# The last stage of a Mamba and mixture-of-experts layer: the layer norm in groups beside the one-hot matmuls, and GpSimd in the work

## The edit

The putting back stays as it is, apart from one of VectorE's two one-hots, which GpSimd makes now with the same instruction. The layer norm is done by groups of eight batches (16 tiles), and the first three groups beside the putting back of later batches. Counted from 0: after the batches 8, 16 and 24 VectorE does the variance of the group before; after batches 11, 19 and 27 ScalarE does its logarithm and exponential on 16 columns; from the second batch after the variance on VectorE makes the offset and then two normalisations per batch, twelve of a group's 16, and ScalarE one per batch for four batches, the other four. A group has four chunks of two batches (four tiles, 512 columns). GpSimd adds each chunk to `X`, one per batch, from the batches 15, 23 and 31 on. Of the fourth group VectorE and ScalarE normalise eight tiles each; GpSimd adds its first and third chunk, VectorE the second and fourth. The first three groups are stored whole, the fourth by chunks of 256 KB. ScalarE loads the set of functions with both logarithm and exponential at the start. All loops over the batches are written out on every engine.

The diff, cut (left out are the same instructions with an index in place of a register, and names of semaphores):

```diff
-    PB = GB // 2
-    AT = GB
-    DE = EG // 2
-    AE = EG - DE
+    GT, CHUNKS = 2 * GB, GB // 2
+    AE = 2
+    ON_DVE, ON_POOL, ON_ACT = 0, 1, 2
...
+        def dve_tiles(g):
+            return 3 if g < G4 - 1 else 2
+        def tiles_of(g, chunk):
+            first = GT * g + 4 * chunk
+            return range(first, first + dve_tiles(g)), range(first + dve_tiles(g), first + 4)
+        def dve_count(g, chunk):
+            return 3 * CHUNKS * g + dve_tiles(g) * (chunk + 1)
+        def act_count(g, chunk):
+            return CHUNKS * g + (4 - dve_tiles(g)) * (chunk + 1)
...
-            def body(n, par):
+            for n in range(B):
                 pe.wait_ge(put_dve, n + 1)
+                pe.wait_ge(put_pool, n + 1)
                 pe.wait_ge(put_act, n + 1)
...
-            nc.scalar.preload_act_table_set(LOG)
+            def inverse(g):
+                act.wait_ge(var_ready, g + 1)
+                nc.scalar.activation(lnv[:, group(g)], part[:, 2, group(g)], ACT.Ln, scale=1.0 / P, bias=eps[:, 0:1]
+                                     ).then_inc(ln_ready, 1)
+                act.wait_ge(ln_ready, g + 1)
+                nc.scalar.activation(rstd[:, group(g)], lnv[:, group(g)], ACT.Exp, scale=-0.5).then_inc(r_ready, 1)
+            def norm(g, chunk):
+                act.wait_ge(shift_ready, g + 1)
+                for t in tiles_of(g, chunk)[1]:
+                    yt = Y[:, t // 2, t % 2, :]
+                    nc.scalar.activation(yt, yt, ACT.Identity, scale=rstd[:, t:t + 1], bias=shift[:, t:t + 1]).then_inc(n_act, 1)
+            nc.scalar.preload_act_table_set(LOG_EXP)
...
+            for n in range(B):
+                places(n)
+                g, i = (n - 11) // GB, (n - 11) % GB
+                if g >= 0:
+                    if i == 0:
+                        inverse(g)
+                    elif 1 <= i < 1 + CHUNKS:
+                        norm(g, i - 1)
+            inverse(G4 - 1)
+            for chunk in range(CHUNKS):
+                norm(G4 - 1, chunk)
+            act.wait_ge(n_act, act_count(G4 - 1, CHUNKS - 1))
...
-                for e in range(DE):
+            def places(n):
+                if n > 1:
                     dve.wait_ge(yp_ready, n - 1)
+                nc.vector.tensor_scalar(put[:, n % 2, ON_DVE, :], row_t[:], slot_ib[:, ON_DVE, n:n + 1],
+                                        slot_wb[:, ON_DVE, n:n + 1], ALU.is_equal, ALU.mult).then_inc(put_dve, 1)
+            def finish(n):
                 dve.wait_ge(yp_ready, n + 1)
+                nc.vector.tensor_tensor(Y[:, n:n + 1], yp[:, n % 2, 0:2 * DM].rearrange("p (c d) -> p c d", c=2), Y[:, n:n + 1],
+                                        ALU.add).then_inc(y_ready, 1)
+                if n + 2 < B:
+                    places(n + 2)
                 dve.wait_ge(y_ready, n + 1)
                 for h in range(2):
+                    nc.vector.bn_stats(st[:, 2 * n + h, :], Y[:, n, h, :]).then_inc(st_ready, 1)
+            def variance(g):
+                gs = group(g)
+                total, diff, var = (part[:, i, gs] for i in range(3))
+                dve.wait_ge(st_ready, GT * (g + 1))
+                nc.vector.tensor_tensor(diff, st[:, gs, 1], st[:, gs, 4], ALU.subtract).then_inc(sq_ready, 1)
+                nc.vector.tensor_tensor(var, st[:, gs, 2], st[:, gs, 5], ALU.add).then_inc(sq_ready, 1)
+                nc.vector.tensor_tensor(total, st[:, gs, 1], st[:, gs, 4], ALU.add).then_inc(sq_ready, 1)
+                dve.wait_ge(sq_ready, 5 * g + 3)
+                nc.vector.scalar_tensor_tensor(diff, diff, P / 4, diff, ALU.mult, ALU.mult).then_inc(sq_ready, 1)
+                dve.wait_ge(sq_ready, 5 * g + 4)
+                nc.vector.tensor_tensor(var, var, diff, ALU.add).then_inc(var_ready, 1)
+                nc.vector.tensor_scalar(mean[:, gs], total, 0.5, None, ALU.mult).then_inc(sq_ready, 1)
+            def offset(g):
+                gs = group(g)
+                dve.wait_ge(sq_ready, 5 * g + 5)
+                dve.wait_ge(r_ready, g + 1)
+                nc.vector.scalar_tensor_tensor(shift[:, gs], mean[:, gs], -1.0, rstd[:, gs], ALU.mult, ALU.mult
+                                               ).then_inc(shift_ready, 1)
+            def norm(t):
+                yt = Y[:, t // 2, t % 2, :]
+                nc.vector.tensor_scalar(yt, yt, mean[:, t:t + 1], rstd[:, t:t + 1], ALU.subtract, ALU.mult).then_inc(n_dve, 1)
+            def add(chunk):
+                g = G4 - 1
+                dve.wait_ge(n_dve, dve_count(g, chunk))
+                dve.wait_ge(n_act, act_count(g, chunk))
+                xv = chunk_of(Xb, g, chunk)
+                nc.vector.tensor_tensor(xv, xv, chunk_of(Y, g, chunk), ALU.add).then_inc(x_dve, 1)
+            mine = [t for g in range(G4) for chunk in range(CHUNKS) for t in tiles_of(g, chunk)[0]]
+            places(0)
+            places(1)
+            for n in range(B):
+                finish(n)
+                g, i = (n - GB) // GB, n % GB
+                if g >= 0:
+                    if i == 0:
+                        variance(g)
+                    elif i >= 2:
+                        if i == 2:
+                            offset(g)
+                        for t in mine[3 * CHUNKS * g + 2 * (i - 2):3 * CHUNKS * g + 2 * (i - 1)]:
+                            norm(t)
+            variance(G4 - 1)
+            offset(G4 - 1)
+            for chunk in range(CHUNKS):
+                for t in tiles_of(G4 - 1, chunk)[0]:
+                    norm(t)
+                if chunk == 2:
+                    add(1)
+            add(3)
...
-            with pool.Fori(0, G4) as g:
-                pool.wait_ge(n_dve, (2 * GB - AT) * g + 2 * PB)
-                xv = X[:, bass.ds(2 * GB * g, 2 * PB), :].rearrange("p (b c) d -> p b c d", c=2)
-                nc.gpsimd.tensor_tensor(xv, xv, Y[:, bass.ds(GB * g, PB)], ALU.add).then_inc(x_pool, 1)
+            def places(n):
+                if n > 1:
+                    pool.wait_ge(yp_ready, n - 1)
+                nc.gpsimd.tensor_scalar(put[:, n % 2, ON_POOL, :], row_t[:], slot_ib[:, ON_POOL, n:n + 1],
+                                        slot_wb[:, ON_POOL, n:n + 1], ALU.is_equal, ALU.mult).then_inc(put_pool, 1)
+            def add(g, chunk):
+                pool.wait_ge(n_dve, dve_count(g, chunk))
+                pool.wait_ge(n_act, act_count(g, chunk))
+                xv = chunk_of(Xb, g, chunk)
+                nc.gpsimd.tensor_tensor(xv, xv, chunk_of(Y, g, chunk), ALU.add).then_inc(x_pool, 1)
+            for n in range(B):
+                places(n)
+                g, i = (n - 15) // GB, (n - 15) % GB
+                if g >= 0 and i < CHUNKS:
+                    add(g, i)
+            for i in range(B - 15 - GB * (G4 - 2), CHUNKS):
+                add(G4 - 2, i)
+            add(G4 - 1, 0)
+            add(G4 - 1, 2)
...
-            with sp.Fori(0, G4) as g:
-                sp.wait_ge(x_dve, g + 1)
-                sp.wait_ge(x_pool, g + 1)
-                tiles = bass.ds(2 * GB * g, 2 * GB)
+            def store(tiles):
                 sp.dma_start(out_v[:, tiles, :], X[:, tiles, :]).then_inc(stored, 16)
-            sp.wait_ge(stored, 16 * G4)
+            for g in range(G4 - 1):
+                sp.wait_ge(x_pool, CHUNKS * (g + 1))
+                store(group(g))
+            for chunk in range(CHUNKS):
+                if chunk % 2 == 0:
+                    sp.wait_ge(x_pool, CHUNKS * (G4 - 1) + chunk // 2 + 1)
+                else:
+                    sp.wait_ge(x_dve, chunk // 2 + 1)
+                first = GT * (G4 - 1) + 4 * chunk
+                store(slice(first, first + 4))
+            sp.wait_ge(stored, 16 * (G4 - 1 + CHUNKS))
```

More of the change, by code:

```diff
@@ L1469, in body @@
                     for g in range(EG):
-                        mm = nc.tensor.matmul(yp[:, par, h * DM:(h + 1) * DM], put[:, par, g, h * P:(h + 1) * P],
-                                              made[g][:, bass.ds(n, 1), :], start=(g == 0), stop=(g == EG - 1))
+                        mm = nc.tensor.matmul(yp[:, n % 2, h * DM:(h + 1) * DM], put[:, n % 2, g, h * P:(h + 1) * P],
+                                              made[g][:, n, :], start=(g == 0), stop=(g == EG - 1))
                 mm.then_inc(yp_ready, 1)
-            by_two(pe, B, body, 3)
         @block.scalar
         def _(act):
-            def places(n, par):
+            def places(n):
                 for e in range(AE):
-                    nc.scalar.activation(dist[:, par, e], row_t[:], ACT.Abs, bias=neg_i[:, e, bass.ds(n, 1)]
-                                         ).then_inc(dist_ready, 1)
-                if not is_at(n, 0, 1):
+                    nc.scalar.activation(dist[:, n % 2, e], row_t[:], ACT.Abs, bias=neg_i[:, e, n:n + 1]).then_inc(dist_ready, 1)
+                if n > 1:
                     act.wait_ge(yp_ready, n - 1)
@@ L1486, in places @@
                     act.wait_ge(dist_ready, AE * n + e + 1)
```

(17 more changed lines are left out.)

40 lines of the change are left out of this document (14 added, 26 removed).

## Baseline

| | us |
|---|---|
| runs of the kernel | 1463.27 median of 3 (1461.69 to 1469.29) |
| the profiled execution, its own time | 1461.25 |
| its span, first to last instruction | 1459.2 |
| busy: TensorE matmuls, VectorE, ScalarE, GpSimd | 1097.3, 1149.3, 887.4, 862.9 |
| bytes moved | 122.76 MB |
| mean granted TensorE clock, of full speed | 0.876 |

### Its profile

One profiled execution on the slowest core, in us unless ns is written; L12 is line 12 of the kernel. 1 busy time (PEld: TensorE's weight loads), 2 busy tenths in 40 slices (PEclk: granted clock), 3 DMA queues, 4 the chain that ended last, 5 costly groups with the idle time before them and its releaser, 6 DMA issues. The chain is left out here.

```text
span 1459.2 us, 16108 instructions
## 1 busy us (share of the span) xinstructions
PE 1097.3 (75%) x4121; PEld 509.5 (35%) x4128; DVE 1149.3 (79%) x1531; ACT 887.4 (61%) x1588; POOL 862.9 (59%) x447
## 2 busy tenths in 40 slices
PE   4667777777778867877877865548886889999891
PEld 2312222222222222222222221125554336666791
DVE  6589999999999999999999999776757962222486
ACT  3656666666666666656656654324431876666894
POOL 0389989989989989989989989511101740000003
PEclk9979889889888889889889887769978999999896
DMA  5753853753752753753852755100000001111003
GB/s 153 170 113 69 173 108 69 172 108 68 172 111 65 172 110 66 172 108 68 172 111 66 173 110 122 57 12 1 1 0 1 21 1 35 41 33 42 0 0 115
DMA packets 48434, 122.76 MB, mean 84 GB/s; under 512 B 5776, under 2 KB 20880, under 8 KB 42256
## 3 DMA queue, kind: packets, MB, share of 16 engines
q1 hardware_dynamic: 46816, 121.01, 36.7%
q10 hardware_dynamic: 1584, 1.36, 0.3%
HBM read 83.55 MB, written 5.24 MB: 61 GB/s over the span
## 5 line engine op out<-in xcount | busy, mean ns | idle before, releaser
L551 POOL TENSOR_TENSOR states<-b_dup,dup 128x1024 f32<-128x1024 f32 x256 | 595.6, 2357 | 59.6 <-DMA dup<-dd 59.6
L638 DVE TENSOR_TENSOR_SCAN da<-da,states 128x1024 f32<-128x1024 f32 x176 | 396.2, 2284 | 51.0 <-ACT da L393 44.4
L393 ACT ACTIVATE da<-dup,decay 128x510 f32<-128x510 f32 x512 | 326.0, 671 | 0.0
L291 PE MATMUL yp<-states,fold 128*64 128x512 f32 x1024 | 274.5, 662 | 15.1 <-DVE states L570 8.8
L530 POOL TENSOR_TENSOR states<-states,X 128x1024 f32<-128x1024 f32 x80 | 188.1, 2351 | 92.0 <-DVE states L638 89.7
L570 DVE TENSOR_TENSOR states<-da,X 128x1024 f32<-128x1024 f32 x176 | 211.3, 1201 | 0.0
L389 ACT ACTIVATE da<-zeros 128x4 f32<-128x4 f32 x193 | 33.4, 173 | 289.9 <-DVE states L570 289.5
L638 DVE TENSOR_TENSOR_SCAN states<-da,states 128x1024 f32<-128x1024 f32 x80 | 182.5, 2282 | 14.0 <-ACT da L393 14.0
L1570 POOL TENSOR_TENSOR X<-X,xhT x4 | 12.0, 2995 | 250.3 <-DVE xhT L1550 250.3
L1428 DVE TENSOR_TENSOR hx<-glx,upx 128x512 f32<-128x512 f32 x64 | 41.3, 684 | 126.6 <-ACT glx L1393 118.2
L291 PEld LDWEIGHTS yp<-states,fold 128*64 128x64 f32 x1024 | 68.1, 148 | 206.4 <-issue 184.2
(11 more groups left out here) (184 smaller groups left out, 1798.5 us busy)
## 6 DMA issues: line engine op xcount, KB each, us to landing
b_dup<-bc_rows SPq DMA_DIRECT2D x32, 1024.0 KB, 9.6
dup<-dd SPq DMA_DIRECT2D x128, 256.0 KB, 10.4
X<-bc_rows SPq DMA_DIRECT2D x64, 512.0 KB, 8.8
out<-X SPq DMA_DIRECT2D x4, 1024.0 KB, 5.2
wg<-in_wgT SPq DMA_DIRECT2D x16, 128.0 KB, 2.1
wu<-in_wuT SPq DMA_DIRECT2D x16, 128.0 KB, 2.1
wd<-in_wdT SPq DMA_DIRECT2D x16, 128.0 KB, 2.2
bc_rows<-bcf SPq DMA_DIRECT2D x16, 64.0 KB, 1.6
```

The lines of the kernel that those rows point to most:

```text
L291: last = nc.tensor.matmul(yp[64 * i:64 * i + 64, :], fold[:], states[:, (2 * step + i) % RING, s, :], start=False, stop=(q == 3 and s == S ...
L393: ins = nc.scalar.activation(factors[:, s, :].rearrange("p (b t) -> p b t", b=2)[:, :, 1:S], src[:, :, 1:S], ACT.Exp, scale=decay[:, col:c ...
L551: nc.gpsimd.tensor_tensor(states[:, i % RING], b_dup[:, par, s0:s0 + SPI, :], dup[:, par, 1, h, g, :].unsqueeze(1).broadcast_to([P, SPI, N ...
L638: nc.vector.tensor_tensor_scan(to.rearrange("p s t -> p (s t)"), factors.rearrange("p s t -> p (s t)"), ring.rearrange("p s t -> p (s t)") ...
```

## Measured

The kernel now needs 0.82% less time.

The changed kernel takes 1453.45 us (median of 5, 1450.14 to 1457.27) against 1463.27 (1461.69 to 1469.29): a ratio of 0.9918, with a 95% interval of 0.9896 to 0.9939. The forecast was 1452, in a range of 1445 to 1463.

What follows compares the result with a forecast made beforehand. One-hot matmuls with busy TensorE and ScalarE were taken to bound the last stage's first part, lone layer norm and stores its second. Loop growth 8.5 less tail saving 19.4 gives -10.9: 1452 us against 1463.27, range 1445 to 1463.

Steps and rivals of the forecast that it cites:

- ScalarE, 6.3 us as the least growth: Loop: normalisations, logarithm and exponential add 2.1 us per group to ScalarE, which has no slack; three groups give 6.3 us.
- VectorE's 13.0 us a group: Loop: VectorE's work per eight batches with one one-hot, twelve normalisations, variance and offset, if nothing stops it: 13.0 us.
- The unrolled loops, nothing: All engines' batch loops written out: costed at nothing, with 2 us either way left in the range.
- The price of an addition for VectorE, 0.86: Loop: each 512-column GpSimd addition costs VectorE 0.86 us of standing, four per group making 3.4 us.
- The one-hot on GpSimd, "I take 0.5": Loop: GpSimd's one-hot takes 0.5 us, bounds 0.34 and 0.70; VectorE's own waits 0.15 a batch, 1.2 us for eight.
- VectorE sets the pace: Loop: VectorE's 17.6 us per eight batches exceeds ScalarE's 16.5, so TensorE waits for VectorE.
- Growth of the loop, 8.5: Last stage while matmuls run: two groups at 17.6 for 14.4 us, plus 2.1, lengthen it by 8.5 us; bounds 6.3 to 11.
- Tail, 11.8: After the last matmul: 6.5 us of work, 1.7 of stops by two GpSimd additions, 3.6 of last store; formerly 31.2.
- earlier stores run beside the norms: Tail: only the last 256 KB store, 3.6 us, was counted; stores before it were taken to overlap the layer norm.
- Complete cover: Rival: GpSimd's work hides in VectorE's PSUM additions and statistics, ScalarE alone sets the loop's pace; 1448 us, chance 0.2.
- The clock: Rival: TensorE's pauses lower its clock grant, batches take 3.2 us for 2.1, up to 1478 or so; chance 0.05.
- Full blocking: Rival: every GpSimd microsecond in the loop stops VectorE; 1465 us, or 1469 with a one-hot of 0.7; chance 0.2.

Runs made afterwards that it cites:

- run 1: Changed kernel with GpSimd's additions for the first three groups cut to the first column of each tile: loop 65.3 us (changed kernel 67.7), tail 10.9.
- run 4: Changed kernel without ScalarE's normalisations and with GpSimd's additions cut to one column per tile, both for the first three groups: loop 61.1 us, tail 10.9.
- run 2: Changed kernel with each GpSimd addition of the first three groups replaced by one more GpSimd one-hot into a spare buffer: loop 67.4 us (changed kernel 67.7).
- run 6: Changed kernel with all additions to X on VectorE, GpSimd making only its one-hot: loop 65.3 us, tail 12.1 (changed kernel 67.7 and 11.9).
- run 8: run 6 with third group stored by chunks, GpSimd making a second one-hot in three of eight batches, normalisations redistributed: loop 73.0 us, tail 9.9, ratio 0.9919.
- run 9: run 6 with third group stored by chunks and four normalisations per group on GpSimd: loop 64.2 us, tail 10.2, median 1449.55, ratio 0.9898.

## Afterwards

### Why the prediction was right, and where its steps were not

- *ScalarE, 6.3 us as the least growth.* Too high: with the additions nearly gone it is 5.1 (run 1). The normalisations are 4.2 of it (run 1 less run 4), eleven at 0.38, since the twelfth comes after ScalarE's last one-hot; the rest, 0.9 in place of 1.65, lies in the batches with logarithm and exponential. The mechanism is as forecast, 2.17 us in a batch with a normalisation.
- *VectorE's 13.0 us a group.* Right as a term: in run 4 VectorE is busy 12.97 of the 14.57 us of the first group with this work.
- *The unrolled loops, nothing.* Right: in run 4 TensorE's batches without logarithm and exponential come at 1.79, as before.
- *The price of an addition for VectorE, 0.86.* Right to the digit, 1.44 - 0.58.
- *The one-hot on GpSimd, "I take 0.5", waiting 0.15 for it.* This step failed twice. It takes 1.22, 0.52 beyond the upper bound, and in the ordinary batch it stops VectorE not at all. The rows of the bounds were other instructions (a write without input, an addition), and neither compares and multiplies with operands of its own for each partition. The Trainium skill, GPSIMD Engine Reference, Engine selection, has one-input work near line rate there; this case measures 1.22 us for 256 columns where VectorE takes 0.36, and the measurement decides.
- *"VectorE sets the pace".* Half right, and here the argument failed. The chain of waits does run through VectorE in these batches, and in batch 19 TensorE waits for it. But I counted GpSimd as having room (8.9 of 17.6 us); at 1.22 it needs 2.4 in a batch with an addition, TensorE waits for it in batch 18, and run 2 shows that this time suffices to make the loop almost as long.
- *Growth of the loop, 8.5.* Measured 7.5: 5.1 for ScalarE's part with the rest, and 2.4 for the additions (run 1). That the forecast came so near is partly luck. What lifted VectorE's sum above ScalarE's 16.5 was the 1.2 of waiting, which no run shows; without it the sum is 13.0 + 3.4 = 16.4 and the forecast growth 6.3. And the 0.72 that I had too little for the one-hot on GpSimd changed the total so little because GpSimd's 2.42 a batch is as long as VectorE's with its stop.
- *Tail, 11.8.* Measured 11.9, by other parts. The instructions of its second half:

```profile
1440.55 1.18 POOL L1630 TENSOR_TENSOR X<-X,xhT 128x512 f32<-128x512 f32 x1 [0.89 <-DVE xhT L1586]
1440.58 1.20 DVE L1570 TENSOR_TENSOR part<-st 128x16 f32<-128x16 f32 x1
1441.76 6.80 SPq L1645 DMA_DIRECT2D out<-X  x5
...
1442.98 2.49 DVE L1586 TENSOR_SCALAR xhT<-xhT,mean,rstd 128x128 f32<-128x128 f32 x6
...
1445.99 1.45 DVE L1586 TENSOR_SCALAR xhT<-xhT,mean,rstd 128x128 f32<-128x128 f32 x2
1447.47 0.69 DVE L1593 TENSOR_TENSOR X<-X,xhT 128x512 f32<-128x512 f32 x1
```

  Three additions stop VectorE, not two: a variance step of 1.20 for 0.18, six normalisations of 2.49 for 1.62, a pair of 1.45 for 0.58, some 2.8 us for my 1.7. The last store needs 1450.9 - 1448.16 = 2.7, not 3.6. The two errors cancel, which is luck. And "earlier stores run beside the norms" was wrong in effect: from the third group's store, issued at 1441.76, 2 MB at 286 GB/s take 7.3 us, and with some 2 of start and end that is the end of the span too. In the changed kernel both ends coincide; in run 6 the transfers were the later one.
- *The rivals.* Complete cover would have shown normalisations at their short duration throughout. The clock would have shown a grant under 1.00 after the start. Neither is there. Full blocking would have stopped VectorE's PSUM addition and statistics beside an addition of GpSimd, and they ran at 0.41 and 0.49, as without one:

```profile
1435.95 2.33 POOL L1630 TENSOR_TENSOR X<-X,xhT 128x512 f32<-128x512 f32 x2
1437.14 0.41 DVE L1556 TENSOR_TENSOR xhT<-yss,xhT 128x256 f32<-128x256 f32 x1
1437.59 0.49 DVE L1562 BATCH_NORM_STATS2 st<-xhT 128x6 f32<-128x128 f32 x2
```

  One sign that I had set for this rival did come, one-hots of 0.7 or more with batches of 2.5 us and above (1.22; 2.57 for batch 19). Its time did not, because these one-hots don't hold VectorE.
- *The additions on GpSimd.* The prediction reckoned that left on VectorE they would bring some 2 us; run 6 shows 2.4 us of loop.

### What to carry to other kernels

An instruction moved to an idle engine is priced on that engine or not at all: bounds from other instructions missed it by a factor of two, and an equally slow VectorE in the same batches hid this. With two buffers between engines the load of each batch counts, not the sum over a group: an engine with room on average stalls the rest when it has two things to do in a batch, at once if both are for that batch (run 8), some batches later if the second is not (run 2). And when a tail is shortened, the transfers that it leaves for the end are its next bound, so outputs are stored in the pieces in which they come.

### What the runs showed of the hardware

GpSimd's compare-and-product with an operand for each partition takes 1.22 us for 256 columns, its normalisation (a difference and a product) 0.80 to 0.91 for 128, and VectorE's one-hot of 0.40 runs inside it. Where two such follow each other on GpSimd, single instructions of VectorE are stretched a little (a 128x16 step of 0.43 for 0.18 in run 2), and some of GpSimd's own (1.49 for 1.22 there). A GpSimd addition of two tensors holds VectorE's normalisations, one-hots and two-input additions for its whole length, but not its addition from PSUM, nor the statistics (0.41, and 0.49 for two). It also goes the other way: in the loops of runs 8 and 9 a GpSimd compare-and-product with an addition of VectorE (0.68) inside took 1.92 for 1.22, and a normalisation 1.50 for 0.80, though each had begun 0.31 before that addition, which kept its length. In the tail of run 9 normalisations took 0.79 to 0.96 beside additions, and those took 0.77 and 0.83; why it differs there, no run shows.
